# Four result buffers instead of two for the expert tiles of an attention and mixture-of-experts kernel, two of them where routing constants lay

## The chip, the core and the metric

The kernel runs on one core of a Trainium2 chip. The core has TensorE (PE, matrix products), VectorE (DVE), ScalarE (ACT), GpSimd (POOL) and SyncE (SP, which here only issues DMAs); each runs its own list of instructions in order and they meet at semaphores. The metric is the time of one execution on the device in microseconds (us). Before the change it was 508.77 us, the median of 3 runs (508.71 to 512.16). The inputs are two sequences of 1024 tokens with 512 features, in float32.

## What is computed

```python
xn = _layernorm(x, axis=-1)
# s: attention with one head over xn
qkv = jnp.einsum('bsh,oh->bso', hidden_states, w_qkv) + b_qkv
probs = jax.nn.softmax(jnp.einsum('bqh,bkh->bqk', q, k) / scaling, axis=-1)
s = jnp.einsum('bsh,oh->bso', jnp.einsum('bqk,bkh->bqh', probs, v), w_out) + b_out
# g: each token goes through 2 of 8 experts
topk_vals, topk_idx = jax.lax.top_k(logits, 2)
h = jnp.einsum('td,edf->etf', xf, expert_w) + expert_b[:, None, :]
expert_out = jax.nn.silu(h)
combined = jnp.einsum('etf,te->tf', expert_out, full_w.reshape(-1, E)).reshape(B, S, D)
y = x + jnp.einsum('bsd,df->bsf', combined, proj_w) + proj_b
g = silu(norm_w * (y / rms))
x = x + s * g
```

## The kernel before

Every float32 factor is split into a high and a low part, and a product is three matmuls of 128x128 by 128x512: high by high, high by low, low by high (`product`, lines 1425 to 1429). The program runs in this order: the weights of attention are folded; sequence 0 goes through attention while the routing is worked out and the rows are scattered to their experts' slots; then 39 expert tiles of 128 slots each; then the attention of sequence 1, together with the projection, the gate and the outputs of both.

**The expert stage.** A tile i takes these steps. SP loads the rows of two tiles with four DMAs (`load_pair`). DVE transposes a tile into PSUM (`turn`, L1212, tile `tp`). ACT copies that to the high part (`g_split`, L897, `st_h`), DVE subtracts for the low part (`g_low`, L1159, `st_l`). PE multiplies with the weights of the tile's expert (`expert`, 12 matmuls into one of two PSUM banks `ab`). DVE loads the number of the tile's expert (L1283) and adds the expert's bias from `bias_e`, from PSUM to the buffer `yt` (`add_bias`, L1287). ACT applies silu in place (`silu`, L901), and SP stores the buffer to `y_scratch` (`store_y`, L513).

In DVE's list each step i is `add_bias(i)`, `g_low(i+2)`, `turn(i+4)`. So PE's tile i+2 needs the low part that stands behind the bias addition of tile i. `yt` has two halves, used in turn; `add_bias(i)` therefore waits until the store of tile i-2 has landed (semaphore `y_st`). `yt` occupies the bytes that held `so`, the output of the first attention, earlier: so the additions of tiles 0 and 1 wait until the last stores of `so` to `s_scratch` have landed (`so_st`, line 1293).

**The first eight tiles** (`PEEL`) are written out; from tile 8 on a loop runs on each engine. During the first eight tiles the last weights are still being prepared. `SPLITS` is the list of the weights in their order (experts 2, 0, 7, 1, 3, 4, 5, 6, then the projection); the texts count its places from 0. A load of 1 MB (`load_raw`, L369) brings one into one of two buffers; ACT copies its two halves to the high part (`w_high`, L906); POOL (for the first of them DVE) subtracts for the low parts (L679, semaphore `w_lp`). ACT's list in step i is `g_split(i+2)`, `silu(i)`, then `w_high(i+4)` for i below 6, and behind steps 0 and 2 the issue of a load: number 7 (expert 6) and number 8 (the projection). Such an issue waits until the low parts of the load two places earlier are done, since its buffer is free then, and it holds up what stands behind it on ACT. PE's tiles 3 to 6 wait for the low parts of the experts 3 to 6.

SP's list in this stage is: store tile i, store tile i+1, load the rows of tiles i+8 and i+9 once the transposes are far enough. Behind the last tile POOL waits for all stores to `y_scratch` before it gathers the results back.

Of the kernel before, what the change touches and what calls it, by code (L numbers as in the profile page):

```python
# [5 lines left out]
P = 128  # L6
F32 = mybir.dt.float32
# [5 lines left out]
ds = bass.ds  # L13
# [27 lines left out]
def gated_attention_moe(nc, x, w_qkv, b_qkv, w_out_t, b_out, router_w, router_b,  # L41
# [5 lines left out]
    G = T // P  # L47
# [55 lines left out]
    with ExitStack() as ctx:  # L103
# [203 lines left out]
        y_st = sems("y_st", 2)  # L307
# [38 lines left out]
        y_stored = [16 * len(range(h, SLOT_TILES, 2)) for h in range(2)]  # L346
# [99 lines left out]
        def _(sp):  # L446
# [64 lines left out]
            def store_y(i, h):  # L511
                sp.wait_ge(silu_d, i + 1)
                sp.dma_start(y_g[ds(i, 1), :, :].rearrange("a p n -> p (a n)"), yt[:, h, :])\  # L513
                    .then_inc(y_st[h], 16)

            def store_pair(i):
                for h in range(2):
                    store_y(i + h, h)
# [8 lines left out]
            with sp.Fori(PEEL // 4, PEEL // 4 + KC // 2) as i:  # L527
                for n in range(2):
                    for h in range(2):
                        store_y(4 * i + 2 * n + h, h)  # L530
                        k = 4 * i + 2 * n + h - PEEL
                        sp.dma_start(nw1_rows[:, ds(k, 1), :], nw_d[ds(k, 1), :, :].rearrange("a p n -> p a n"))\
                            .then_inc(nw_in, 16)
                    load_next(4 * i + 2 * n + 8, n)
            with sp.Fori(PEEL // 4 + KC // 2, LOOPED // 4) as i:
                for n in range(2):
                    store_pair(4 * i + 2 * n)
                    load_next(4 * i + 2 * n + 8, n)
            store_pair(LOOPED)
            load_next(LOOPED + 8, 0)  # L540
            store_y(LAST, LAST % 2)
# [23 lines left out]
            for q in range(2):  # L565
                sp.wait_ge(y_st[q], y_stored[q])
# [45 lines left out]
        def _(pool):  # L612
# [101 lines left out]
            for q in range(2):  # L714
                pool.wait_ge(y_st[q], y_stored[q])
# [45 lines left out]
        def _(act):  # L761
# [159 lines left out]
            for i in range(PEEL):  # L921
                g_split(i + 2, i % 2)
                silu(i, i % 2)
# [4 lines left out]
            with act.Fori(PEEL // 2, LOOPED // 2) as i:  # L928
                for h in range(2):
                    g_split(2 * i + h + 2, h)  # L930
                    silu(2 * i + h, h)
# [6 lines left out]
            for i in range(LOOPED, SLOT_TILES):  # L938
# [4 lines left out]
                silu(i, i % 2)  # L943
# [63 lines left out]
        def _(dve):  # L1007
# [274 lines left out]
            def add_bias(i, h, first=False):  # L1282
                e = dve.value_load(texp[0:1, ds(i, 1)], min_val=0, max_val=E - 1)  # L1283
                dve.wait_ge(ab_full, U["e", 0] + i + 1)
                if not first:
                    dve.wait_ge(y_st[h], 8 * (i - h))
                vec.tensor_tensor(yt[:, h, :], ab[:, (U["e", 0] + h) % 2, :],  # L1287
                                  bias_e[:, ds(e, 1), :].rearrange("p a n -> p (a n)"), ALU.add).then_inc(ab_read, 1)

            for i in range(PEEL):  # L1290
                if i < 2:

                    dve.wait_ge(so_st[i], 16 + 8 * GB)
                    dve.wait_ge(be_in, 16 * E)
                add_bias(i, i % 2, i < 2)
                g_low(i + 2, i % 2)
                turn(i + 4, i % 4, i // 4 + 1)
            with dve.Fori(PEEL // 4, LOOPED // 4) as i:
                for q in range(4):
                    add_bias(4 * i + q, q % 2)  # L1300
# [8 lines left out]
            for i in range(LOOPED, SLOT_TILES):  # L1309
                add_bias(i, i % 2)  # L1310
# [459 lines left out]
```

## Time and profile before

| | us |
|---|---|
| median of 3 runs | 508.77 |
| lowest, highest run | 508.71, 512.16 |
| the profiled execution | 513.05 |
| its span, first to last instruction | 511.3 |
| around the span | 1.75 |
| TensorE busy in the span | 490.4 (96%) |
| VectorE busy | 301.1 (59%) |
| ScalarE busy | 206.7 (40%) |
| GpSimd busy | 197.6 (39%) |

The rows further below are from the profiled execution; their times count from the start of its span. PE is TensorE, PEld its weight load, DVE VectorE, ACT ScalarE, POOL GpSimd; a q behind the name is the engine's sequencer, which waits and issues DMAs. L1287 is line 1287 of the kernel before. A bracket at the end of a row gives the idle time of the engine ahead of the instruction and what ended it. A busy PE is not PE at its peak, since matmuls overlap. The mean granted clock of TensorE over the span was 0.996.

### The profile page before, as it was taken

The page shows a single profiled execution, that of the slowest core. Times are in us where ns is not written, and L with a number is a line of the kernel's source. Part 1 is how long each engine was busy: PE and PEld are TensorE (multiplying, and loading weights), DVE is VectorE, ACT ScalarE, POOL GpSimd, SP SyncE. Part 2 cuts the span into 40 slices and gives each one's busy share as a digit, 9 for nine tenths or more (in the row PEclk, how much of TensorE's full clock was granted, in tenths as well). Part 3 has the DMA queues.
Part 4 walks back from the last instruction along what each step waited for, and adds up shares of the span by engine and source line. Part 5 has one row for each costly group of instructions (what it writes and reads, how often), then busy time and mean ns, then how long its engine had stood idle before and what let it go on. Part 6 is the DMA issues. An engine that isn't in the chain of part 4 may idle for free.

```text
span 511.3 us, 7307 instructions
## 1 busy us (share of the span) xinstructions
PE 490.4 (96%) x2234; PEld 398.3 (78%) x2235; DVE 301.1 (59%) x454; ACT 206.7 (40%) x300; POOL 197.6 (39%) x286
## 2 busy tenths in 40 slices
PE   4999999999999999679999999999999999999995
PEld 1678787888888888558878888888888888888884
DVE  2556262676221637568888889862584744567452
ACT  1166373152112343554444444422652461525550
POOL 3044310005887841651000000644567863366143
PEclk9999999999999999899999999999999999999999
DMA  8764999902788399867976666898233552232212
GB/s 263 293 227 155 380 381 370 387 15 103 239 302 301 137 281 284 244 202 222 277 226 198 200 193 194 272 292 316 82 107 121 165 186 62 92 114 63 83 39 85
DMA packets 68363, 104.21 MB, mean 204 GB/s; under 512 B 5728, under 2 KB 29808, under 8 KB 68336
## 3 DMA queue, kind: packets, MB, share of 16 engines
q1 hardware_dynamic: 54064, 65.03, 39.9%
q0 software_dynamic: 7360, 25.19, 14.6%
q10 hardware_dynamic: 6912, 13.64, 8.0%
q8 instruction: 16, 0.26, 0.2%
q14 instruction: 11, 0.09, 0.0%
HBM read 60.32 MB, written 43.52 MB: 203 GB/s over the span
## 4 chain that ended last, share of the span: by engine, by line
PE 87%; DMA 6%; DVE 2%; issue 2%; POOL 1%; ACT 1%; DVEq 0%; SPq 0%
PE ab L1427 19%; PE ab L1429 19%; PE ab L1428 19%; PE sc L1427 6%; PE sc L1429 6%; PE sc L1428 6%; PE tp L1433 4%; PE sc L1444 3%; DMA xb<-in_proj_w 2%; DMA s_scratch<-so 2%; PE tp L1478 2%; DMA y_scratch<-yt 1%; DMA raw_o<-in_w_out_t 1%; PE sc L1507 1%; PE ab L1452 1%
## 5 line engine op out<-in xcount | busy, mean ns | idle before, releaser
L685 POOL DMA_INDIRECT y<-y_scratch,pos x32 | 31.2, 974 | 105.2 <-PE ab L1429 90.2
L1427 PE MATMUL ab<-W,st_h 128*128 x156 | 62.2, 399 | 7.5 <-DVE st_l L1159 7.4
L1429 PE MATMUL ab<-W,st_l 128*128 x156 | 61.4, 394 | 0.0
L1428 PE MATMUL ab<-W,st_h 128*128 x156 | 61.3, 393 | 0.0
L668 POOL DMA_INDIRECT rows_scratch<-xb,pos x32 | 31.2, 974 | 52.4 <-DVEq L1155 44.2
L1427 PE MATMUL sc<-xt_h,t_h 128*128 128x512 f32 x128 | 50.2, 393 | 0.0
L1429 PE MATMUL sc<-xt_h,t_l 128*128 128x512 f32 x128 | 49.9, 390 | 0.0
L1428 PE MATMUL sc<-xt_l,t_h 128*128 128x512 f32 x128 | 49.8, 389 | 0.0
L1427 PEld LDWEIGHTS ab<-W,st_h 128*128 128x128 f32 x156 | 29.6, 190 | 16.2 <-issue 10.3
L1220 DVE TENSOR_REDUCE small<-sc 128x1 f32<-128x1024 f32 x16 | 19.6, 1224 | 31.8 <-PE sc L1429 21.7
L1287 DVE TENSOR_TENSOR yt<-ab,bias_e 128x512 f32<-128x512 f32 x39 | 26.8, 686 | 18.8 <-DMA y_scratch<-yt 10.5
L901 ACT ACTIVATE yt<-yt 128x512 f32<-128x512 f32 x39 | 24.7, 632 | 27.1 <-DVE yt L1287 27.1
L897 ACT CAST st_h<-tp 128x512 fp32r<-128x512 f32 x39 | 22.9, 587 | 30.9 <-PE ab L1429 27.8
L1429 PEld LDWEIGHTS ab<-W,st_l 128*128 128x128 f32 x156 | 29.7, 190 | 6.3
L1428 PEld LDWEIGHTS ab<-W,st_h 128*128 128x128 f32 x156 | 29.7, 190 | 6.0
L1052 DVE SCALAR_TENSOR_TENSOR t_l<-ab,tb,t_h 128x512 fp32r<-128x512 f32 x16 | 12.0, 750 | 34.5 <-ACT t_h L797 34.5
L797 ACT ACTIVATE t_h<-ab,tb 128x512 fp32r<-128x512 f32 x16 | 11.0, 690 | 42.2 <-PE ab L1429 40.1
L1429 PEld LDWEIGHTS sc<-xt_h,t_l 128*128 128x128 f32 x128 | 24.0, 188 | 5.0
L1427 PEld LDWEIGHTS sc<-xt_h,t_h 128*128 128x128 f32 x128 | 24.0, 188 | 4.8
L1428 PEld LDWEIGHTS sc<-xt_l,t_h 128*128 128x128 f32 x128 | 24.1, 188 | 4.8
L1212 DVE STREAM_TRANSPOSE tp<-xn 128x512 f32<-128x512 f32 x24 | 26.4, 1102 | 2.4
L1212 DVE STREAM_TRANSPOSE tp<-xg 128x512 f32<-128x512 f32 x23 | 25.3, 1104 | 3.2 <-DMA xg<-rows_scratch 1.0
(258 smaller groups left out, 1216.0 us busy)
## 6 DMA issues: line engine op xcount, KB each, us to landing
rows_scratch<-xn ACTq DMA_DIRECT2D x3, 3328.0 KB, 19.4
y_scratch<-yt SPq DMA_DIRECT2D x39, 256.0 KB, 2.7
xb<-in_expert_w POOLq DMA_DIRECT2D x6, 1024.0 KB
xn<-rows_scratch SPq DMA_DIRECT2D x48, 128.0 KB, 3.0
xg<-rows_scratch SPq DMA_DIRECT2D x44, 128.0 KB
rows_scratch<-xs SPq DMA_DIRECT2D x16, 256.0 KB, 6.1
xb<-rows_scratch SPq DMA_DIRECT2D x16, 256.0 KB, 6.3
x<-in_x SPq DMA_DIRECT2D x16, 256.0 KB, 3.2
```

Source lines behind the costliest of these rows:

```text
L668: pool.indirect_dma_start(slots_d, bass.IndirectOffsetOnAxis(pos[:, g:g + 1], 0), sent_rows[:, g % GB, :], None).then_inc(sent[g % GB], 16)
L685: pool.indirect_dma_start(y[:, q, :], None, y_d, bass.IndirectOffsetOnAxis(pos[:, GB * s + p:GB * s + p + 1], 0))\
L897: nc.scalar.copy(st_h[:, h, :, :], tp[:, h, :, :]).then_inc(g_hi, 1)
L901: nc.scalar.activation(yt[:, h, :], yt[:, h, :], ACT.Silu).then_inc(silu_d, 1)
L1212: vec.transpose(tp[:, q % 2, :, :].rearrange("p c (r s) -> p c r s", r=4), rows[q].rearrange("p (r q c) -> p c r q", r=4, c=KC)).then_inc( ...
L1220: link(vec.tensor_reduce(small[:, at, 0:1], sc[:, n % 2, :, :], AX.XY, ALU.max, negate=True))
L1287: vec.tensor_tensor(yt[:, h, :], ab[:, (U["e", 0] + h) % 2, :], bias_e[:, ds(e, 1), :].rearrange("p a n -> p (a n)"), ALU.add).then_inc(ab ...
L1427: nc.tensor.matmul(dst, lh, rh, start=start, stop=False)
L1428: nc.tensor.matmul(dst, lh, rl, start=False, stop=False)
L1429: return nc.tensor.matmul(dst, ll, rh, start=False, stop=stop)
L1433: last = nc.tensor.transpose(tp[:, h, c, :], src[:, c * P:(c + 1) * P], ident[:, :])
L1444: last = nc.tensor.matmul(sc[:, n // 2, n % 2, :], every_fourth(raw[2][:, c, :], n), raw[3][:, c, :], start=(c == 0), stop=(c == KC - 1))
```

## The change

The constants of the routing (`tri`, `rank8`, `thr`, `slot_i`, 2,784 bytes per partition together) and a new buffer `yt_own` (4,096 bytes) share their bytes; the constants are last read before the expert stage. `yt_own` gives two of now four buffers of results, the old place over `so`, named `yt_so`, the two others. Tile i uses buffer i modulo 4, each buffer has its own semaphore `y_st`, and `add_bias(i)` waits for the store of tile i-4. Tiles 0 and 1 go to `yt_own` and wait for no store; the wait for the last stores of `so` moves to tiles 2 and 3. ACT's loop takes four tiles a turn instead of two. SP and POOL wait for four semaphores ahead of the gathers instead of two.

```diff
-        tri = sb("tri", [P, P])
-        rank8 = sb("rank8", [P, G, E])
-        thr = sb("thr", [P, E, G])
-        slot_i = sb("slot_i", [P, SLOT_TILES, E])
+
+        with ExitStack() as a:
+            tri = sb("tri", [P, P], F32, a)
+            rank8 = sb("rank8", [P, G, E], F32, a)
+            thr = sb("thr", [P, E, G], F32, a)
+            slot_i = sb("slot_i", [P, SLOT_TILES, E], F32, a)
+        yt_own = sb("yt_own", [P, 2, D])
...
-            yt = sb("yt", [P, 2, D], F32, a)
+            yt_so = sb("yt_so", [P, 2, D], F32, a)
+        yt = (yt_own[:, 0, :], yt_own[:, 1, :], yt_so[:, 0, :], yt_so[:, 1, :])
...
-        y_stored = [16 * len(range(h, SLOT_TILES, 2)) for h in range(2)]
+        y_stored = [16 * len(range(h, SLOT_TILES, 4)) for h in range(4)]
...
             for i in range(0, PEEL, 2):
-                store_pair(i)
+                store_pair(i, i % 4)
                 load_next(i + 8, i // 2 % 2)
...
-            for q in range(2):
+            for q in range(4):
                 pool.wait_ge(y_st[q], y_stored[q])
             gather_pair(0)
...
             def silu(i, h):
                 act.wait_ge(ab_read, 2 + U["e", 0] + i + 1)
-                nc.scalar.activation(yt[:, h, :], yt[:, h, :], ACT.Silu).then_inc(silu_d, 1)
+                nc.scalar.activation(yt[h], yt[h], ACT.Silu).then_inc(silu_d, 1)
...
-            with act.Fori(PEEL // 2, LOOPED // 2) as i:
-                for h in range(2):
-                    g_split(2 * i + h + 2, h)
-                    silu(2 * i + h, h)
+            with act.Fori(PEEL // 4, LOOPED // 4) as i:
+                for q in range(4):
+                    g_split(4 * i + q + 2, q % 2)
+                    silu(4 * i + q, q)
...
                 if not first:
-                    dve.wait_ge(y_st[h], 8 * (i - h))
-                vec.tensor_tensor(yt[:, h, :], ab[:, (U["e", 0] + h) % 2, :],
+                    dve.wait_ge(y_st[h], 4 * (i - h))
+                vec.tensor_tensor(yt[h], ab[:, (U["e", 0] + h) % 2, :],
                                   bias_e[:, ds(e, 1), :].rearrange("p a n -> p (a n)"), ALU.add).then_inc(ab_read, 1)
 
             for i in range(PEEL):
-                if i < 2:
-
-                    dve.wait_ge(so_st[i], 16 + 8 * GB)
+                if i == 0:
                     dve.wait_ge(be_in, 16 * E)
-                add_bias(i, i % 2, i < 2)
+                if i in (2, 3):
+
+                    dve.wait_ge(so_st[i - 2], 16 + 8 * GB)
+                add_bias(i, i % 4, i < 4)
                 g_low(i + 2, i % 2)
                 turn(i + 4, i % 4, i // 4 + 1)
```

The instructions of the changed kernel stand in the same order on every engine, apart from ACT's longer loop; what moves is the waits. On DVE, at the start of the expert stage (the addition of tile 0, then the low part of tile 2 and the transpose of tile 4, then tile 1), stood before:

```order
L1212 STREAM_TRANSPOSE tp<-xg 128x512 [waits g_lo,pair_in1] x2
L1283 TENSOR_LOAD texp [waits be_in,so_st0]
L1283 ISA x2
L1287 ISA [waits ab_full]
L1287 TENSOR_TENSOR yt<-ab,bias_e 128x512
L1159 TENSOR_TENSOR st_l<-tp,st_h 128x512 [waits g_hi]
L1212 STREAM_TRANSPOSE tp<-xn 128x512 [waits g_lo,pair_in0]
L1283 TENSOR_LOAD texp [waits be_in,so_st1]
```

and now:

```order
L1216 STREAM_TRANSPOSE tp<-xg 128x512 [waits g_lo,pair_in1] x2
L1287 TENSOR_LOAD texp [waits be_in]
L1287 ISA x2
L1291 ISA [waits ab_full]
L1291 TENSOR_TENSOR yt_own<-ab,bias_e 128x512
L1163 TENSOR_TENSOR st_l<-tp,st_h 128x512 [waits g_hi]
L1216 STREAM_TRANSPOSE tp<-xn 128x512 [waits g_lo,pair_in0]
L1287 TENSOR_LOAD texp
```

The wait for the stores of `so` (`so_st0`, `so_st1`) is gone from the loads of the expert number of tiles 0 and 1. On DVE at tile 2, its addition waited for the store of tile 0 (`y_st0`):

```order
L1283 TENSOR_LOAD texp
L1283 ISA x2
L1287 ISA [waits y_st0,ab_full]
L1287 TENSOR_TENSOR yt<-ab,bias_e 128x512
L1159 TENSOR_TENSOR st_l<-tp,st_h 128x512 [waits g_hi]
```

and there stands now:

```order
L1287 TENSOR_LOAD texp [waits so_st0]
L1287 ISA x2
L1291 ISA [waits ab_full]
L1291 TENSOR_TENSOR yt_so<-ab,bias_e 128x512
L1163 TENSOR_TENSOR st_l<-tp,st_h 128x512 [waits g_hi]
```

The wait for `so` has moved here, and that for tile 0's store has moved on to tile 4. ACT's list in steps 0 to 2 is the same in both kernels but for the buffers' names; in the changed kernel it reads (`wr_in0` and `wr_in1` tell of landed weight loads, `w_lp` of POOL's subtractions, `g_t` of DVE's transposes):

```order
L910 CAST W<-xb 128x1024 [waits wr_in0]
L373 DMA xb<-in_expert_w 128x4x512 [waits w_lp]
L901 CAST st_h<-tp 128x512 [waits ab_full,g_t]
L905 ACTIVATE yt_own<-yt_own 128x512 [waits ab_read]
L910 CAST W<-xb 128x1024 [waits wr_in0]
L901 CAST st_h<-tp 128x512 [waits ab_full,g_t]
L905 ACTIVATE yt_so<-yt_so 128x512 [waits ab_read]
L910 CAST W<-xb 128x1024 [waits wr_in1]
L373 DMA xb<-in_proj_w 128x4x512 [waits w_lp]
L901 CAST st_h<-tp 128x512 [waits ab_full,g_t]
```

Nothing moved here: the split of tile 3 stands behind the issue of load 7, and the split of tile 5 behind the issue of the projection's load.

## Rows read from the trace of the kernel before

**Rows 1.** Stretches: us, busy us (instructions) by engine, PE clock, DMA share, GB/s.

```profile
200.00:229.00 29.00, 21.71 (x85) 16.53 (x83) 16.32 (x21) 15.06 (x21) 15.52 (x7) 0.94 0.81 236
229.00:320.00 91.00, 90.77 (x397) 74.43 (x398) 79.06 (x101) 41.33 (x69) 3.54 (x2) 1.00 0.73 215
320.00:511.00 191.00, 185.78 (x884) 154.78 (x882) 111.88 (x146) 79.90 (x117) 101.75 (x179) 1.00 0.43 139
```

**Rows 2.** Waits, whole span: engine, line <- releaser: us in total, times, longest.

```profile
DVE yt L1287 <- DMA y_scratch<-yt: 10.5, 9, 3.7
PE ab L1427 <- DVE st_l L1159: 7.4, 4, 3.9
```

**Rows 3.** Timeline of PE: start, us, instruction [idle before <-releaser]; tiles 2 to 6.

```profile
209.47 0.49 PE L1427 MATMUL ab<-W,st_h 128*128 x1 [3.85 <-DVE st_l L1159]
...
213.91 0.39 PE L1427 MATMUL ab<-W,st_h 128*128 x1
...
219.75 0.39 PE L1427 MATMUL ab<-W,st_h 128*128 x1
...
222.25 0.39 PE L1429 MATMUL ab<-W,st_l 128*128 x1
225.56 0.49 PE L1427 MATMUL ab<-W,st_h 128*128 x1 [2.93 <-DVE st_l L1159]
```

**Rows 4.** Stretches behind PE's long waits, columns as in rows 1.

```profile
209.40:213.90 4.50, 4.43 (x12) 3.51 (x13) 3.48 (x4) 2.98 (x4) 3.48 (x2) 0.62 0.84 244
213.90:216.80 2.90, 2.90 (x13) 2.06 (x11) 1.29 (x2) 1.21 (x3) 1.30 (x1) 1.00 0.94 295
225.00:230.00 5.00, 3.97 (x16) 3.05 (x17) 3.89 (x5) 3.84 (x6) 2.23 (x1) 1.00 0.26 94
```

**Rows 5.** Chain of waits that ended last, 195 to 235 us: start, us, what.

```profile
198.02 8.97 DMA s_scratch<-so
...
207.01 0.55 DVEq L1283
...
208.04 0.70 DVE yt L1287
...
209.42 5.84 DMA y_scratch<-yt
...
215.45 0.70 DVE yt L1287
216.19 10.43 DMA xb<-in_proj_w
...
227.60 0.59 ACT st_h L897
...
229.04 0.49 PE ab L1427
```

**Rows 6.** Timeline of DVE: the two transposes ahead of the first bias addition.

```profile
202.15 2.14 DVE L1212 STREAM_TRANSPOSE tp<-xg 128x512 f32<-128x512 f32 x2 [0.99 <-DMA xg<-rows_scratch]
```

**Rows 7.** Timeline of ACT: weight copies, the split of tile 2, the issue of load 7.

```profile
201.94 2.00 ACT L906 CAST W<-xb 128x1024 fp32r<-128x1024 f32 x2 [7.61 <-DMA xb<-in_expert_w]
203.85 0.57 ACT L897 CAST st_h<-tp 128x512 fp32r<-128x512 f32 x1
...
208.77 0.39 ACTq L369 DMA_DIRECT2D xb<-in_expert_w  x1
```

**Rows 8.** Timeline of POOL: pairs of subtractions for the low parts of weights.

```profile
203.08 4.69 POOL L679 TENSOR_TENSOR W<-xb,W 128x1024 fp32r<-128x1024 f32 x2 [11.09 <-ACT W L906]
...
217.83 4.82 POOL L679 TENSOR_TENSOR W<-xb,W 128x1024 fp32r<-128x1024 f32 x2 [2.63 <-ACT W L906]
```

**Rows 9.** DMA, five windows: issues (count, KB each, median us to landing); queue (packets, MB, share).

```profile
bias_e<-in_expert_b SPq DMA_DIRECT2D x8, 256.0 KB, 6.9
...
xn<-rows_scratch SPq DMA_DIRECT2D x1, 128.0 KB, 11.3
...
xb<-in_expert_w ACTq DMA_DIRECT2D x1, 1024.0 KB, 10.3
...
xb<-in_expert_w ACTq DMA_DIRECT2D x1, 1024.0 KB, 5.8
...
q10 hardware_dynamic: 78, 0.16, 103.9%
```

The windows are those of issue: 182 to 186.3 us, 195.06 to 195.6, 195.9 to 196.4 and 208.7 to 209.2 us; the queue's row is that of 211.8 to 212.2 us.

More of the change, by code:

```diff
@@ L306, in gated_attention_moe @@
         silu_d = sem("silu_d")
-        y_st = sems("y_st", 2)
+        y_st = sems("y_st", 4)
         nw_in = sem("nw_in")
@@ L512, in store_y, with store_pair @@
                 sp.wait_ge(silu_d, i + 1)
-                sp.dma_start(y_g[ds(i, 1), :, :].rearrange("a p n -> p (a n)"), yt[:, h, :])\
+                sp.dma_start(y_g[ds(i, 1), :, :].rearrange("a p n -> p (a n)"), yt[h])\
                     .then_inc(y_st[h], 16)
-            def store_pair(i):
-                for h in range(2):
-                    store_y(i + h, h)
+            def store_pair(i, h):
+                store_y(i, h)
+                store_y(i + 1, h + 1)
             for i in range(0, PEEL, 2):
-                store_pair(i)
+                store_pair(i, i % 4)
                 load_next(i + 8, i // 2 % 2)
@@ L529, in _ @@
                     for h in range(2):
-                        store_y(4 * i + 2 * n + h, h)
+                        store_y(4 * i + 2 * n + h, 2 * n + h)
                         k = 4 * i + 2 * n + h - PEEL
@@ L536, in _ @@
                 for n in range(2):
-                    store_pair(4 * i + 2 * n)
+                    store_pair(4 * i + 2 * n, 2 * n)
                     load_next(4 * i + 2 * n + 8, n)
-            store_pair(LOOPED)
+            store_pair(LOOPED, 0)
             load_next(LOOPED + 8, 0)
-            store_y(LAST, LAST % 2)
+            store_y(LAST, LAST % 4)
             load_next(ROWS - 1, 1, 1)
@@ L712, in add_x1 @@
                 pool.tensor_tensor(so1[:, j % 2, :], so1[:, j % 2, :], x1[:, j % 2, :], ALU.add).then_inc(o1_done, 1)
-            for q in range(2):
+            for q in range(4):
                 pool.wait_ge(y_st[q], y_stored[q])
@@ L922, in _ @@
                 g_split(i + 2, i % 2)
-                silu(i, i % 2)
+                silu(i, i % 4)
                 if i < LATE - AHEAD:
@@ L927, in _ @@
                     load_next(BY_POOL + 1 + i // 2)
-            with act.Fori(PEEL // 2, LOOPED // 2) as i:
-                for h in range(2):
-                    g_split(2 * i + h + 2, h)
-                    silu(2 * i + h, h)
+            with act.Fori(PEEL // 4, LOOPED // 4) as i:
+                for q in range(4):
+                    g_split(4 * i + q + 2, q % 2)
+                    silu(4 * i + q, q)
             def own_split(i):
@@ L942, in _ @@
                     own_split(i + 2)
-                silu(i, i % 2)
+                silu(i, i % 4)
             def c_split(p):
@@ L1299, in _ @@
                 for q in range(4):
-                    add_bias(4 * i + q, q % 2)
+                    add_bias(4 * i + q, q)
                     g_low(4 * i + q + 2, q % 2)
@@ L1309, in _ @@
             for i in range(LOOPED, SLOT_TILES):
-                add_bias(i, i % 2)
+                add_bias(i, i % 4)
                 if i + 2 < SLOT_TILES:
```

## The prediction

> **What bounds the kernel now.** I read the four long stretches first [rows 1]. From 229 us on TensorE (PE) is busy 90.77 of 91 us, and then 185.78 us up to its last matmul; before 200 us it lacks only the start. In 200 to 229 us it is busy 21.71 of 29 us. So the hole to win from is 7.3 us wide, it lies in the first eight expert tiles, and since PE never waits behind it, a microsecond won there should reach the end whole. The list of waits says the same [rows 2]: PE waits 7.4 us for VectorE (DVE), four times. It also lists 10.5 us in nine waits of the bias addition for its own earlier store; most of these fall in the steady loop, where PE does not wait, so they are worth nothing.
>
> The matmuls show where the 7.4 us lie [rows 3]: 3.85 us ahead of tile 2 (209.47), 2.93 ahead of tile 6 (225.56), 0.47 ahead of tile 7. Eleven steps from 219.75 to 222.25 give 0.227 us a matmul, 2.73 a tile of twelve. Tile 2 took 213.91 - 209.47 = 4.44 us, 1.71 too long: the granted clock was 0.62 there, partly the lower of its two levels (1.2 of 2.4 GHz), after an idle stretch; behind the 2.93 us it stayed at 1.00 [rows 4]. Idle and clock together cost 9 us.
>
> The chain of waits names the causes [rows 5]. The store of the attention output (s_scratch<-so) takes 8.97 us, to 206.99. Only then does DVE load the tile's expert number (207.01) and add the bias of tile 0 (208.04). Its result is stored at 209.42; the store lands 5.84 us later, and so tile 2's addition waits to 215.45. Behind that addition ScalarE (ACT) issues the load of the projection weights at 216.19, which takes 10.43 us. ACT must copy that load before it splits tile 7 (227.60), and tile 7 starts at 229.04. Two links of this chain are the change's business: the store of so and the store of yt. The third, the projection load, is not.
>
> **The change, step by step.**
>
> *Tile 0.* Its result no longer lies where so lies, so the wait for the store goes; the other two conditions are met by then: bias_e was issued before 186.3 and takes some 7 us [rows 9], and tile 0's matmuls end a tile before tile 1's, 205.62 - 2.73 = 202.9. DVE is free after its two transposes, 202.15 + 2.14 = 204.29 [rows 6], so the addition moves from 208.04 to 204.3. The low part of tile 2 follows 0.7 us later, at 205.7 at the latest; tile 1 ends at 209.47 - 3.85 = 205.62. The 3.85 us go, and with them the 1.71 of the clock: tile 2 ends near 208.4 instead of 213.9, 5.5 us earlier.
>
> *Tile 3: what is late next.* ACT splits tile 3 only behind the DMA that loads expert weights number 7 of the list, and this waits until GpSimd (POOL) has finished its pair of subtractions, 203.08 + 4.69 = 207.77 [rows 8]. With the issue (0.39), the copy (about 0.6, as 203.85 [rows 7]) and DVE's subtraction (0.7), tile 3 starts near 209.6 against 213.91. PE waits 1.2 us; 4.3 us of lead are left. Tile 4 follows without a gap, to about 215.1.
>
> *Load 7.* It was issued at 208.77 [rows 7] and can now go at 207.8, 1 us earlier. It took 5.8 us [rows 9]. But tile 0's store, now issued near 206.4, is ahead of it on the same DMA engines: 256 KB at the 295 GB/s of 213.9 to 216.8 [rows 4] are 0.9 us. It lands between 213.6 and 214.5; I take 214.2, beside 214.56 before. Most of the lead ends here.
>
> *Projection load.* ACT issues it behind the copy of load 7, so at 214.2 instead of 216.19, 2.0 us earlier (POOL's condition is its second pair, which can run right behind the first and ends near 207.8 + 4.8 = 212.6). Its duration is the open cost. The two other loads of 1 MB that ACT issues here took 5.8 and 10.3 us [rows 9], and its own row 10.43. It will have the store of tile 2 ahead of it that came behind it before, but also less late traffic from the store of tile 0. I take 9.4, nearer to its own row than to the 8.0 between the other two: it lands at 223.6, 3.0 us before 226.62. From landing to tile 7 the trace has 229.04 - 226.62 = 2.4 us, so tile 7 starts at 226.0. **The sum is 3.0 us.** Both ends: with 10.43 and load 7 at 214.5, tile 7 starts at 227.3, 1.7 us; with 5.8 the load no longer decides. Then tile 6 does: its weights need load 7 (214.2), a copy of 1 us (half of the pair at 201.94 [rows 7]) and POOL's pair of 4.82 [rows 8], so it starts at 220.1 at best and tile 7 at 222.9, 6.1 us earlier. (Tile 5 is split behind that copy too: 214.2 + 1.0 + 0.6 + 0.7 gives 216.6 with the hand-overs, 1.5 us behind tile 4; it ends at 219.3.) An upward bound is the slowest transfer of this stretch, 11.3 us for a quarter of a row pair [rows 9]: tile 7 at 227.9, 1.1 us.
>
> *All else* is free as long as its cover holds. In the loop PE is covered for 90.77 of 91 us and waits on none of the nine store waits. ACT's loop of four tiles drops seven branches, with ACT 45% busy there. The two further semaphores that SP and POOL wait for before the gathers are satisfied with the last stores, as before. Moved addresses (1,312 bytes per partition more) change no instruction. If the loop's cover were gone, its waits would cost up to the 10.5 us listed, but those are removed, not added.
>
> Against the profiled execution (513.05 us, span 511.3) this gives 510.0. The median of the runs shown is 508.77, so I predict 508.77 - 3.0 = **505.8 us**.
>
> **Rivals.**
>
> *The lead is lost again before tile 7 (no change).* If the projection load keeps 10.43 us, PE, done with tile 6 near 222.9, idles until about 227.0, 4.1 us. After 3.85 us the clock fell and cost 1.71; after 2.93 it did not [rows 4]. So 2.0 us are won and 1.7 lost: 0.3 us, 508.5. The profiled execution is also 4.3 us longer than the median, so part of the stalls may not occur in a plain run at all; that too ends here. The Trainium skill ("TensorE: Matmul & The Clock Gate", Part 1) holds that the throttled state is the default and activity lifts it, which agrees with the 0.62 behind the long idle.
>
> *The projection load is fast.* Then POOL's weights for tile 6 decide: 4.5 to 6.1 us, 502.7 to 504.3. For it: load 7 itself took 5.8. Against it: three of the four long transfers here took over 10.
>
> *Slower.* Place: the DMA engines between 206 and 216 us. The stores of tiles 0 and 1 now run beside load 7 instead of behind it. If the engines serve SP's and ACT's queues in turn, both stores are paid by load 7, 2 x 0.9 = 1.8 us; the row pair for tiles 8 and 9 (256 KB in 512-byte pieces, more than 1 us) and the store of tile 2 then come ahead of the projection load. It decides once these push the projection's landing past 226.6, that is from 2.0 us of delay on; with 3 us and the clock's 1.71, tile 7 is late by 1.0 and ends 2.7 us later: about 511.5. Against it stands a row: at 211.8 to 212.2 the ACT queue (q10) had all DMA engines (103.9%), though tile 0's store had been issued on SP's queue (q1) at 209.42 [rows 5, 9]. So in this trace what came first ran first. The Trainium skill ("DMA: Bandwidth & Descriptors", Queues, rings and completion order) says that each DMA engine goes round its queues packet by packet; by that rule this rival is the forecast, 511.5 us. The trace disagrees in this stretch.
>
> *The change doesn't do what it says:* another condition holds the first addition at 208. The load of the expert number starts 0.02 us after the store's landing [rows 5], so hardly.
>
> **How the numbers follow.** Forecast (projection load decides, 1.7 to 4.5 us won): 0.42. Lead lost again (0.3, between 1.7 and -0.5): 0.28. Fast load: 0.17. Slower: 0.11. Not as it says: 0.02. The forecast's own range is 504.3 to 507.1. From 503.6 to 510.0 lie the forecast (0.42), the case of no change (0.28), the slower part of the fast load (0.07) and the milder half of the slower case (0.05): 0.82. One per cent, about what a measurement of this kernel tells from no change, is 5.1 us. Faster by more than that is half of the fast load, 0.09; slower by more (over 513.9) needs both delays and a clock drop longer than any seen, 0.02; within it, 0.89.
>
> **What would show each step.** Tile 0's addition at 204.3 and tile 2 on PE at 205.7 without clock loss (the store of so gone from the chain). Tile 3's split on ACT right behind a load issued at 207.8. Load 7 landing near 214.2, the projection load issued there and landing near 223.6; a PE wait of about 1.2 us ahead of tile 3, 1.5 ahead of tile 5, 1 ahead of tile 6 and 3 ahead of tile 7, with granted clock 1.00. In the chain of waits the store of yt should be missing, and POOL's subtraction and load 7 stand there instead. I am wrong if the projection load takes under 8 us (more won), if the clock falls before tile 7 (nothing won), or if load 7 lands after 215.

## The result, and the profile after

| | before | after |
|---|---|---|
| median, us (runs) | 512.27 (18) | 507.05 (18) |
| lowest, highest run, us | 508.71, 514.81 | 503.95, 511.17 |
| the profiled execution, us | 513.05 | 506.94 |
| its span, us | 511.3 | 505.2 |
| TensorE busy in the span, us | 490.4 (96%) | 487.9 (97%) |

The ratio of the times, after to before, is 0.9918, with a 95% interval of 0.9896 to 0.994: the change wins 4.2 us of 512.27, which is within 1% of no change. Two later comparisons of the same two kernels gave 0.9909 [0.9878, 0.9939] and 0.9955 [0.9929, 0.9981]; the plain mean of the three is 0.9927, or 3.7 us. The 508.77 us of the three runs known ahead was a low draw for the kernel before.

The stretches of the changed kernel that answer to [rows 1] (us; busy us and instructions of PE, PEld, DVE, ACT, POOL; PE clock, DMA share, GB/s):

```profile
200.00:229.00 29.00, 24.68 (x105) 19.23 (x104) 20.62 (x27) 18.20 (x25) 19.06 (x8) 1.00 0.89 258
229.00:320.00 91.00, 91.00 (x404) 75.30 (x403) 80.42 (x102) 41.19 (x69) 2.61 (x3) 1.00 0.74 215
320.00:505.00 185.00, 179.78 (x857) 149.58 (x855) 106.58 (x139) 77.04 (x112) 99.29 (x177) 0.99 0.42 138
```

The hole is where it was, in 200 to 229 us, and has shrunk from 7.3 to 4.3 us. The clock in it is 1.00 instead of 0.94, and in the loop behind it PE is busy for 91.00 of 91 us (90.77 before). What PE waits for there, from the list of waits in answer to [rows 2] (us, times, longest), and the four places in the timeline of PE in answer to [rows 3]:

```profile
PE ab L1432 <- DVE st_l L1163: 2.8, 3, 2.0
PE ab L1432 <- DVE yt_own L1291: 1.5, 1, 1.5
```

```profile
208.01 0.49 PE L1432 MATMUL ab<-W,st_h 128*128 x1 [0.40 <-DVE st_l L1163]
...
214.16 0.50 PE L1432 MATMUL ab<-W,st_h 128*128 x1 [0.42 <-DVE st_l L1163]
218.70 0.50 PE L1432 MATMUL ab<-W,st_h 128*128 x1 [1.49 <-DVE yt_own L1291]
...
223.76 0.49 PE L1432 MATMUL ab<-W,st_h 128*128 x1 [2.03 <-DVE st_l L1163]
```

The wait of 3.85 us ahead of tile 2 is gone. So is that of 2.93 us ahead of tile 6, which came from the store of tile 2: in the kernel before, the addition of tile 4 stood waiting for it (timeline of DVE).

```profile
224.13 0.69 DVE L1287 TENSOR_TENSOR yt<-ab,bias_e 128x512 f32<-128x512 f32 x1 [3.74 <-DMA y_scratch<-yt]
```

Four short waits stand ahead of tiles 3, 5, 6 and 7 now, 4.34 us together, and none is followed by a lower clock. Where the time was won is read from the first matmul of the tiles 0, 8 and 38 (timeline of PE), before and after:

```profile
200.01 0.39 PE L1427 MATMUL ab<-W,st_h 128*128 x1
...
231.87 0.39 PE L1427 MATMUL ab<-W,st_h 128*128 x1
...
314.35 0.39 PE L1427 MATMUL ab<-W,st_h 128*128 x1
```

```profile
199.30 0.39 PE L1432 MATMUL ab<-W,st_h 128*128 x1
...
226.59 0.39 PE L1432 MATMUL ab<-W,st_h 128*128 x1
...
308.19 0.39 PE L1432 MATMUL ab<-W,st_h 128*128 x1
```

From tile 0 to tile 8 it took 31.86 us before and 27.29 now: 4.57 us won. From tile 8 to tile 38, the loop and the last tiles, it took 82.48 and now 81.60, another 0.88 us. 0.7 us were won ahead of tile 0, where no instruction changed, and 0.1 us lost behind tile 38; together that is the 6.1 us between the two spans.

The loop was not covered wholly before: six of the nine waits in [rows 2] lie in it, 3.9 of the 10.5 us, and some of them reached PE. Its busy time hides most of that, since a matmul's record lasts 0.39 us and the next begins 0.23 us behind it, so that a delay of up to 0.16 us leaves no idle time. All four profiled executions with two buffers, of the kernel before and of versions further below, took longer from tile 8 to tile 38 (82.3 to 84.1 us) than the ten with four (81.6 in nine of them, 81.9 in the other).

The chain of waits that ended last, 193 to 235 us (start, us, what), in answer to [rows 5]:

```profile
195.25 9.99 DMA xb<-in_expert_w
...
206.08 5.66 DMA xb<-in_expert_w
211.76 0.38 ACT W L910
...
212.72 0.59 ACT st_h L901
213.33 0.70 DVE st_l L1163
```

Neither the store of `so` nor that of `yt` stands in it any more. Loads 6 and 7 stand there, and behind load 7's copy (L910) the split of tile 5 (L901).

### The profile page after: what moved, and what is told of

It is laid out like the page before. It is cut to its first block, busy times and chain, and to the rows that moved or that the text cites. A ratio compares the mean times of both kernels' runs of the same rounds, so it can differ in the third digit from the quotient of the medians.

```text
span 505.2 us, 7291 instructions
## 1 busy us (share of the span) xinstructions
PE 487.9 (97%) x2234; PEld 397.2 (79%) x2235; DVE 302.2 (60%) x454; ACT 206.7 (41%) x300; POOL 198.0 (39%) x286
## 4 chain that ended last, share of the span: by engine, by line
PE 87%; DMA 4%; DVE 4%; issue 2%; ACT 1%; POOL 1%; DVEq 0%; SPq 0%; ACTq 0%
PE ab L1432 19%; PE ab L1433 19%; PE ab L1434 19%; PE sc L1432 6%; PE sc L1434 6%; PE sc L1433 6%; PE tp L1438 4%; PE sc L1449 3%; DMA xb<-in_expert_w 3%; PE tp L1483 2%; DMA raw_o<-in_w_out_t 1%; PE sc L1512 1%; PE ab L1457 1%; DVE y L1326 1%; PE sc L1515 1%
## 5 line engine op out<-in xcount | busy, mean ns | idle before, releaser
L1432 PE MATMUL ab<-W,st_h 128*128 x156 | 61.1, 392 | 4.3 <-DVE st_l L1163 2.8
L1433 PE MATMUL ab<-W,st_h 128*128 x156 | 60.7, 389 | 0.0
L901 ACT CAST st_h<-tp 128x512 fp32r<-128x512 f32 x39 | 22.9, 588 | 38.3 <-PE ab L1434 31.2
L1163 DVE TENSOR_TENSOR st_l<-tp,st_h 128x512 fp32r<-128x512 f32 x39 | 26.4, 680 | 7.4 <-ACT st_h L901 7.4
L1432 PE MATMUL ab<-v_h,p_h 128*128 128x512 f32 x64 | 25.5, 399 | 0.0
```

The lines of the kernel that those rows point to most:

```text
L901: nc.scalar.copy(st_h[:, h, :, :], tp[:, h, :, :]).then_inc(g_hi, 1)
L1163: vec.tensor_tensor(st_l[:, h, :, :], tp[:, h, :, :], st_h[:, h, :, :], ALU.subtract).then_inc(g_lo, 1)
L1432: nc.tensor.matmul(dst, lh, rh, start=start, stop=False)
L1433: nc.tensor.matmul(dst, lh, rl, start=False, stop=False)
```

## Experiments

The change does two things at once: tile 0's result no longer lies where `so` lies, and there are four buffers instead of two. Theory 1 is that of the prediction: the gain comes from the place (the wait for the store of `so` is gone), and what remains is set by load 7 and the projection's load. Theory 2 is that it comes from the number of buffers. Where an expectation names other theories it says which. Each ratio below is to the kernel before, run beside it on the same chip.

### Two buffers, both off the place of `so`

```diff
-        yt = (yt_own[:, 0, :], yt_own[:, 1, :], yt_so[:, 0, :], yt_so[:, 1, :])
+        yt = (yt_own[:, 0, :], yt_own[:, 1, :], yt_own[:, 0, :], yt_own[:, 1, :])
...
-                    dve.wait_ge(y_st[h], 4 * (i - h))
+                    dve.wait_ge(y_st[(h + 2) % 4], 4 * (i - h) + 16 * (h >= 2))
...
-                if i in (2, 3):
-
-                    dve.wait_ge(so_st[i - 2], 16 + 8 * GB)
-                add_bias(i, i % 4, i < 4)
+                add_bias(i, i % 4, i < 2)
```

> The changed kernel with only two buffers, both in the bytes of the routing constants; each addition waits for the store of two tiles before, as in the kernel before, and no tile lies over so. Theory 1 (the wait for the store of so is what cost, the depth hardly matters, because tile 7 is held by the projection load anyway): tile 2 starts right behind tile 1, tile 7 within 1 us of the changed kernel's 24.5 us behind tile 0; ratio 0.992 to 0.995, at most 1 us behind the changed kernel. Theory 2 (the depth is half of the gain): additions of tiles 2 to 5 wait for stores of 4 to 8 us again, tile 6 or 7 waits over 3 us more on PE; ratio 0.997 or more.

Measured: 509.07 us, ratio 0.9921 [0.9893, 0.9949]. The waits for the stores of two tiles before are back in the list of waits (200 to 240 us), but PE's waits in the first eight tiles stay short, 1.50 us at most (the first two in the timeline of PE):

```profile
DVE yt_own L1291 <- DMA y_scratch<-yt_own: 5.0, 3, 3.2
```

```profile
206.55 0.49 PE L1429 MATMUL ab<-W,st_h 128*128 x1 [0.36 <-DVE st_l L1163]
...
210.74 0.50 PE L1429 MATMUL ab<-W,st_h 128*128 x1 [1.21 <-DVE st_l L1163]
```

By place alone 4.0 us are won (0.0079 x 512.67, the median of the kernel before beside it), as theory 1 says; the changed kernel beside them won 4.7 us (0.9909). From tile 8 to tile 38 its profiled execution took 83.0 us, 1.4 more than the changed kernel's.

### Four buffers, tiles 0 and 1 still over `so`

```diff
-        yt = (yt_own[:, 0, :], yt_own[:, 1, :], yt_so[:, 0, :], yt_so[:, 1, :])
+        yt = (yt_so[:, 0, :], yt_so[:, 1, :], yt_own[:, 0, :], yt_own[:, 1, :])
...
-                if i in (2, 3):
-
-                    dve.wait_ge(so_st[i - 2], 16 + 8 * GB)
+                if i < 2:
+                    dve.wait_ge(so_st[i], 16 + 8 * GB)
```

> The changed kernel with its four buffers in the other order: tiles 0 and 1 lie over so and wait for its store, tiles 2 and 3 take the free bytes. Four buffers, but the first wait stays. Theory 1: PE waits nearly 4 us ahead of tile 2 with the lower clock behind it (tile 2 takes 4.4 us); only the link from tile 0's store to the issue of the projection load goes, worth about 1 us since that issue then waits for load 7 and GpSimd's second pair (214.6 to 215.2 instead of 216.2): ratio 0.997 to 0.999. Theory 2 (depth is half of the gain): 2.9 us before tile 6 go too, ratio 0.993 to 0.995.

Measured: 510.28 us, ratio 0.9943 [0.9914, 0.9971]: 2.9 us, as theory 2 had it; theory 1's range begins where the interval ends. The chain shows the store of `so` again, and then both loads. The store took 7.81 us here, not 8.97 as in [rows 5], and the wait ahead of tile 2 was 2.76 us with the clock at 1.00 behind it, not nearly 4 us with a lower one as theory 1 had it; so part of the distance to theory 1 may be this execution's shorter store. The last wait of PE, ahead of tile 7, is followed by a lower clock (both waits in the timeline of PE, then stretches, columns as above):

```profile
198.52 7.81 DMA s_scratch<-so
...
208.18 5.78 DMA xb<-in_expert_w
...
214.68 9.65 DMA xb<-in_proj_w
```

```profile
208.88 0.50 PE L1431 MATMUL ab<-W,st_h 128*128 x1 [2.76 <-DVE st_l L1163]
...
226.74 0.50 PE L1431 MATMUL ab<-W,st_h 128*128 x1 [2.92 <-DVE st_l L1163]
```

```profile
225.00:230.00 5.00, 3.26 (x10) 2.66 (x11) 3.88 (x5) 3.46 (x6) 4.53 (x2) 0.80 0.35 113
230.00:235.00 5.00, 5.00 (x20) 3.98 (x19) 3.38 (x6) 1.81 (x4) 0.20 (x1) 0.85 0.55 164
```

So each half wins more than half of the gain alone, 4.0 and 2.9 us, and both together 4.7, not 6.9: by the medians the halves overlap, though the intervals, some 1.5 us to either side, do not settle it. The chain gives the reason: the waits for `so` and for tile 0's store lie in series in it [rows 5], and taking either away lets PE run until load 7 and the projection's load stop it.

### The projection's copies later

If the projection's load is what is late next, PE should not have to wait for it: tile 7 needs no weights of the projection, it only stands behind their copy on ACT. Here ACT copies them in steps 6 and 7 instead of 4 and 5.

```diff
-                if i < LATE - AHEAD:
+                if i < 4:
                     w_high(i + AHEAD)
+                elif i >= 6:
+                    w_high(i + 2)
```

> The changed kernel with ScalarE's two copies of the projection weights moved from steps 4 and 5 to steps 6 and 7, behind the splits of tiles 8 and 9; the loads are issued as before. Theory (tile 7 is held by the landing of the projection load, through ScalarE's order alone): the 2.0 us that PE waits ahead of tile 7 go and nothing takes their place before the loop, so 2 us less than the changed kernel, ratio to the kernel before 0.987 to 0.989. Rival (tile 7 is held by something else that ends at about the same time, such as DVE's additions behind stores): tile 7 gains under 0.5 us, ratio as for the changed kernel, 0.991 to 0.993.

Measured: 505.21 us, ratio 0.9838 [0.9799, 0.9876] from six runs, better than expected and faster than both kernels. The wait ahead of tile 7 is gone, though its profiled execution was the longest of the six (507.45 us): load 7 took 8.91 us there (chain), tile 5's split stood behind its copy (PE's wait in the timeline), and the clock fell behind that wait (stretch).

```profile
205.27 8.91 DMA xb<-in_expert_w
```

```profile
216.60 0.79 PE L1434 MATMUL ab<-W,st_h 128*128 x1 [3.68 <-DVE st_l L1165]
```

```profile
215.00:220.00 5.00, 3.40 (x8) 2.73 (x9) 4.02 (x5) 3.33 (x6) 4.67 (x2) 0.50 0.92 299
```

The same edit to ACT's list in the kernel before:

> The kernel before, with only ScalarE's two copies of the projection weights moved from steps 4 and 5 to 6 and 7. Theory (the buffers and the projection copy hold the same tiles one behind the other, so neither gives its full worth alone): the bias additions of tiles 4 and 5 still wait for the stores of tiles 2 and 3, which land with the projection load, so tiles 6 and 7 hardly move; ratio 0.996 to 1.000. Rival (the projection copy is the one bottleneck and the buffers are beside the point): as much as it gave on the changed kernel, about 3.5 us, ratio 0.993.

Measured: 511.45 us, ratio 0.9993 [0.9961, 1.0025]. That is the theory's range, and the rival's 0.993 is outside the interval. The chain of its profiled execution is held by three stores, so the copy was not what limited it:

```profile
197.92 9.71 DMA s_scratch<-so
...
210.06 5.91 DMA y_scratch<-yt
...
217.55 7.87 DMA y_scratch<-yt
```

And in the version with two buffers off the place of `so`:

> Two buffers, both in the free bytes (as in the run own_two), and the late copies of the projection. Theory (with the projection copy out of the way it is the depth that pays): the addition of tile 5 waits for the store of tile 3, which lands with the projection load, so tile 7 stays where it was: ratio 0.990 to 0.993, some 3 us behind proj_late. Rival (depth is worth nothing anywhere): ratio 0.983 to 0.986, as proj_late.

Measured: 510.47 us, ratio 0.9963 [0.9935, 0.9992]: the rival is refuted, and the theory's range is just missed too. With this edit two buffers are some 2.6 to 6.4 us behind four (0.9963 against 0.9838 above and 0.9913 further below, each on another chip and beside its own runs of the kernel before); without it they were 0.6 us behind (0.9921 against 0.9909), less than the intervals can tell from nothing. The number of buffers, worth little in the change as made, is worth more once the projection's copy is out of the way; how much more is not settled, and part of it lies in the loop (84.1 us from tile 8 to tile 38, against 81.6).

### Shorter stores

```diff
+            def store_short(i):
+                sp.wait_ge(silu_d, i + 1)
+                sp.dma_start(y_g[i, :, 0:32], yt[i][:, 0:32]).then_inc(y_st[i], 16)
...
-                store_pair(i, i % 4)
+                if i < 4:
+                    store_short(i)
+                    store_short(i + 1)
+                else:
+                    store_pair(i, i % 4)
```

> The changed kernel with the results of tiles 0 to 3 stored only in their first 32 of 512 columns (the rest of these rows is set to zero much earlier, at the start of the first attention's output): 0.94 MB less on the DMA engines while loads 7 and 8 are in flight. First come, first served (what the trace of before suggested): load 7 keeps about 5.7 us, the projection load, with 0.5 to 0.75 MB less ahead of it, lands 2 to 3 us earlier; with tile 7 no longer held, 1.5 to 2 us below the changed kernel, ratio 0.987 to 0.989. Queues served in turn: load 7 itself is 1 to 2 us shorter as well, and tile 6 moves too: ratio 0.983 to 0.986. DMA traffic of the stores doesn't matter: ratio 0.991.

Not shown are the DMA that sets the rows to zero and SP's wait for it. This kernel leaves out 480 of the 512 columns of the results of these tiles.

Measured: 506.0 us, ratio 0.989 [0.9846, 0.9934]. The interval reaches into the ranges of all three theories, so the time doesn't choose among them. Load 7 took 5.50 us (5.66 in the changed kernel): in these two executions the stores of tiles 0 and 1 cost it 0.16 us at most, not the 0.6 to 0.9 of the prediction. The projection's load took 7.46 us (9.57), but in two other executions of the changed kernel it took 6.5 and 8.9, so what the later stores cost it is not shown.

### More edits on the version with late copies

The splits of tiles 3 and 5 go ahead of load 7's issue and copy, and PE fetches the expert's number ahead of its wait for the low parts:

```diff
-                g_split(i + 2, i % 2)
+                if i not in (1, 3):
+                    g_split(i + 2, i % 2)
                 silu(i, i % 4)
                 if i < 4:
-                    w_high(i + AHEAD)
+                    w_high(i + AHEAD) if i != 2 else g_split(5, 1)
+                    if i == 2:
+                        w_high(6)
...
+                if i == 0:
+                    g_split(3, 1)
...
-                    pe.wait_ge(*lows_done(SPLITS.index(i)))
-                expert(i, i % 2)
+                    lows = lows_done(SPLITS.index(i))
+                expert(i, i % 2, lows)
```

> The changed kernel with the late copies of the projection (as in the run proj_late) and two more moves: ScalarE splits tile 3 ahead of the issue of load 7 and tile 5 ahead of the copy of load 7, and TensorE fetches the expert's number before it waits for that expert's low parts instead of behind it. Theory (what is left ahead of tiles 3, 5 and 6 is order, not work): the profiled waits of 0.4, 0.4 and about 1 us of the changed kernel go, the wait of 3.7 us that the run proj_late showed ahead of tile 5 moves to tile 6, which the low parts of load 7 hold; 1 to 2 us below proj_late, ratio 0.980 to 0.982. Rival (the DMA queues set the pace, so that every order waits for the same landings): no more than 0.3 us below proj_late, ratio 0.983 to 0.985.

Measured: 506.7 us, ratio 0.9898 [0.9862, 0.9935]: a miss for the theory and for the rival. But for 0.49 us ahead of tile 3, the small waits were gathered ahead of tile 6, where GpSimd's low parts decide, and there the clock fell (timeline of PE, then the stretch):

```profile
219.65 0.69 PE L1439 MATMUL ab<-W,st_h 128*128 x1 [2.62 <-POOL W L683]
```

```profile
220.00:225.00 5.00, 5.00 (x16) 3.90 (x16) 1.58 (x2) 0.59 (x1) 0.00 (x0) 0.68 1.10 267
```

Was that scatter? The two versions were run once more, with the changed kernel and with a fourth version beside them:

> The changed kernel once more, beside the other three of this call. All theories: ratio to the kernel before 0.989 to 0.994, as in its two earlier comparisons (0.9918 and 0.9909). Its profile shows either small waits ahead of tiles 3, 5, 6 and 7 (0.4, 0.4, 1.5 and 2.0 us), or, if the row pair of tiles 2 and 3 takes over 14 us to land again, one wait of about 4 us ahead of tile 2.

> The changed kernel with ScalarE's two copies of projection weights two steps later, once more, to settle whether it beats the version with three further edits. Theory 1 (the further edits merge small waits into one long wait, which costs clock): ratio 0.983 to 0.987, below the next run of this call. Theory 2 (the two versions are equal and the first comparison was scatter): ratio 0.986 to 0.990, equal to the next run within the intervals.

> The version with late projection copies, with tiles 3's and 5's row splits ahead of the seventh load's issue and copy, and with the expert number fetched ahead of the wait for the low parts, once more. Theory 1 (merged waits cost clock): ratio 0.988 to 0.992, with a wait of over 2.5 us ahead of tile 6 and a granted clock under 0.8 behind it. Theory 2 (equal): ratio 0.986 to 0.990.

> The version of the run before, and one of the eight halves of low parts that GpSimd makes for the expert weights (2.4 us each) is made by VectorE, so that ScalarE's wait for GpSimd ahead of the seventh load ends about 1.2 us earlier and GpSimd is done 2.4 us earlier with the last pair. Theory (GpSimd's pairs set tile 6): the wait ahead of tile 6 falls by 1.2 to 2.4 us, to under 1.4, the clock stays at 1.00, ratio 0.980 to 0.985. Rival (the landing of the seventh load is set by the traffic on the DMA engines, not by when it is issued): the load lands when it did, the wait stays at about 2.6 us, ratio 0.988 to 0.990.

The fourth version takes one half of load 5's low parts off GpSimd's list (the waits that count these halves change with it; they are not shown):

```diff
-            for m in range(BY_VEC, LATE):
+            for m in [m for m in range(BY_VEC, LATE) if m != 3]:
...
                 g_low(i + 2, i % 2)
+                if i == 0:
+                    w_low(3)
```

Measured, the four beside one another:

| version | us | ratio | interval |
|---|---|---|---|
| changed kernel | 508.8 | 0.9955 | 0.9929 to 0.9981 |
| late copies | 507.56 | 0.9913 | 0.9883 to 0.9944 |
| three further edits | 508.84 | 0.9948 | 0.9919 to 0.9978 |
| and one half on DVE | 509.74 | 0.9948 | 0.9917 to 0.998 |

All four lie above every range that was expected of them, the changed kernel too (0.9955 against 0.989 to 0.994), so the order among them is what can be read. The changed kernel's profiled execution has the small waits, as expected: 0.99, 1.39 and 1.56 us ahead of tiles 5, 6 and 7, with the clock at 1.00. Late copies are 0.4% ahead of the changed kernel here, with overlapping intervals, and were 0.7% ahead the first time (0.9838 against 0.9909), with intervals that don't overlap: about half a per cent, if the two comparisons are averaged. The further edits show no gain over the changed kernel. Theory 1 of these expectations has the sign right, and the intervals of late copies and further edits overlap, so more than the sign is not settled.

The fourth version's theory failed in the time. Its profiled execution, the shortest of its twelve (504.45 us), looks as the theory wanted: a short wait ahead of tile 6 (timeline of PE), and the clock at 1.00 from 200 to 230 us.

```profile
218.89 0.49 PE L1443 MATMUL ab<-W,st_h 128*128 x1 [1.17 <-POOL W L683]
```

That of the third version shows what the same list of instructions becomes when load 7 lands late: GpSimd's last pair begins late (chain), and behind PE's wait of 4.16 us for it the clock is low (stretch).

```profile
205.94 8.95 DMA xb<-in_expert_w
...
216.04 4.70 POOL W L683 x2
```

```profile
220.80:225.00 4.20, 4.13 (x11) 3.30 (x12) 1.33 (x2) 0.29 (x1) 0.00 (x0) 0.59 1.02 265
```

That the longer executions of the fourth version go this way too is argued, not shown; its mean granted clock over its twelve runs, 0.9948, is as low as the third version's 0.9947. GpSimd was in any case not what held load 7: it was issued 5.77 us behind the start of tile 0, against 5.71 in the third version, in both right behind the copy of load 6, which had just landed.

### The changed kernel once more

> The changed kernel itself, unedited, as the yardstick for the other kernels of this series, which share its chip and its runs of the kernel before. My theory: the profiled gain was won in the first eight expert tiles (tile 0 to tile 8 in 27.3 us instead of 31.9, so 4.6 us), and the ratio comes out near 0.992 again. If the profiled difference was mostly a luckier start (0.7 us ahead of the expert stage), the ratio should come nearer to 0.997.

Measured: 508.63 us, ratio 0.9909 [0.9878, 0.9939], near the first comparison's 0.9918. Its profiled execution (span 509.1) has the wait ahead of tile 2 that the change was to take away, from another cause: the last quarter of the rows of tiles 2 and 3 took 14.62 us to land (chain, then timelines of SP and PE):

```profile
192.20 14.62 DMA xg<-rows_scratch
206.96 0.55 DVEq L1287
```

```profile
194.45 5.92 SPq L480 DMA_DIRECT2D xn<-rows_scratch  x4
200.42 2.30 SPq L504 DMA_DIRECT2D s_scratch<-so  x1
```

```profile
210.25 0.49 PE L1432 MATMUL ab<-W,st_h 128*128 x1 [3.91 <-DVE st_l L1163]
```

In the changed kernel's execution shown first, the same four issues of SP took 1.80 us:

```profile
193.02 1.80 SPq L480 DMA_DIRECT2D xn<-rows_scratch  x4
```

Why they took 5.92 here is open. So an execution can lose at tile 2 what the change wins there; a gain read from one profiled execution is one draw.

## Why the prediction was right, point by point

The forecast was 505.8 us, 3.0 below the median known then, in a range of 503.6 to 510.0, and most likely within 1%. Measured were 507.05 and 4.2 us won. The base was 3.5 us low (508.77 of three runs, 512.27 of 18), and the gain 1.2 us short by the ratio (2.2 by the medians' difference, 5.2); the two errors partly cancel, and that the time itself came within 1.3 us is to that extent luck.

**Tile 0 and tile 2: right.** The addition of tile 0 was forecast 4.3 us behind the start of tile 0 on PE (8.0 before) and came 3.10 us behind it, earlier because DVE did not wait again for the rows of tiles 2 and 3 (0.99 us in [rows 6]); tile 2 followed 5.44 us behind that start (5.7 forecast, 9.45 before) with no wait and no loss of clock. The timeline of DVE, which now runs from the transposes of [rows 6] straight into the addition:

```profile
200.37 2.13 DVE L1216 STREAM_TRANSPOSE tp<-xg 128x512 f32<-128x512 f32 x2
202.40 0.68 DVE L1291 TENSOR_TENSOR yt_own<-ab,bias_e 128x512 f32<-128x512 f32 x1
```

**Tile 3: right in kind, too long.** Its split stands behind load 7's issue on ACT, as forecast, and this waited for GpSimd's pair (201.27 + 4.78 = 206.05, timeline of POOL, below). PE waited 0.40 us, not 1.2, since load 5 landed earlier than in [rows 7] (its copy began 0.83 us behind tile 0's start, against 1.93), and with it GpSimd's pair [rows 8].

```profile
201.27 4.78 POOL L683 TENSOR_TENSOR W<-xb,W 128x1024 fp32r<-128x1024 f32 x2 [9.97 <-ACT W L910]
```

**Load 7: the term that was mis-sized.** Forecast to land 14.2 us behind the start of tile 0, it landed at 211.74, 12.44 behind it. Of the 1.75 us, 1.0 is its earlier issue, which followed from load 5's earlier landing (luck: nothing changed ahead of tile 0), and 0.6 the price set for tile 0's store, which was not paid: the load took 5.66 us (5.8 in [rows 9]). The prediction added the store's time to the load's, as if the DMA engines had nothing to spare. But while load 7 was under way in the kernel before they moved 1.37 MB, 237 GB/s on average, and in the changed kernel 1.67 MB in about the same time, 295 GB/s: there was room for SP's additional 0.29 MB (0.62 against 0.33).

```profile
206.08 0.38 ACTq L373 DMA_DIRECT2D xb<-in_expert_w  x1
...
211.77 0.38 ACTq L373 DMA_DIRECT2D xb<-in_proj_w  x1
...
221.36 1.05 ACT L910 CAST pw_h<-xb 128x1024 fp32r<-128x1024 f32 x1 [4.84 <-DMA xb<-in_proj_w]
```

**The projection's load: right.** It was issued right behind load 7 and took 9.57 us (9.4 forecast). From its landing to tile 7 it took 2.4 us again (221.34 to 223.76). So tile 7 came 24.46 us behind tile 0, 1.53 earlier than the 25.99 forecast, and nearly all of that is load 7's 1.75. The other waits: 0.42 ahead of tile 5 (1.5 forecast), 1.49 ahead of tile 6 (1 forecast; PE fetches the expert's number only behind GpSimd's pair, which ended at 217.65, and began 1.05 us later; with the fetch moved ahead it began 0.13 us behind the pair, at 220.87 behind 216.04 + 4.70, in the third version's second execution), 2.03 ahead of tile 7 (3 forecast).

**All else free: wrong by 0.9 us, to the good.** The prediction put the store waits in the loop at nothing, as PE's busy time suggested. No wait for `y_scratch` is left on DVE, and from tile 8 to tile 38 PE is 0.88 us faster (82.48 to 81.60, above). Nor do most of the 10.5 us of these waits lie in the loop, as the prediction says: six of the nine do, but 6.6 of the 10.5 us lie in the first eight tiles, 3.74 of them in the wait behind which PE stood ahead of tile 6.

**The rivals.** In the execution shown the projection's load decides tile 7, so the forecast's case holds there; 4.57 us is at its edge to the case where GpSimd's weights decide, and ahead of tile 6 these did cost 1.49 us. The slower rival priced the rows of two tiles at 256 KB, but they are four DMAs of 128 KB [rows 9], 512 KB; and the argument set against it, that what comes first runs first, does not hold in every execution. The duration of load 7 in all fourteen profiled executions, what SP's queue moved while it was under way, and the duration of the projection's load, from the view of DMA issues and queues:

| | load 7, us from issue to landing | SP's queue meanwhile, MB | projection's load, us |
|---|---|---|---|
| tiles 0 and 1 over `so`: before, with late copies, four buffers | 5.8, 5.8, 5.8 | 0.33, 0.36, 0.34 | 10.4, 8.3, 9.6 |
| tiles 0 and 1 off `so`: changed kernel, three executions | 5.7, 8.1, 7.1 | 0.62, 1.02, 1.03 | 9.6, 6.5, 8.9 |
| two buffers off `so`; with late copies | 6.0, 8.0 | 0.66, 1.12 | 8.7, 5.5 |
| late copies, twice | 8.9, 7.8 | 1.33, 1.13 | 5.4, 5.7 |
| with three further edits, twice; and one half on DVE | 6.1, 9.0, 5.7 | 0.66, 1.42, 0.83 | 7.6, 7.2, 6.8 |
| short stores | 5.5 | 0.34 | 7.5 |

In the three executions where the additions of tiles 0 and 1 wait for `so`, the load is never long; in the ten others with full stores it is over 7 us in six. In these six SP's queue moved over 1 MB while the load was under way, in all others 0.83 MB or less. A longer load also meets more of SP's work, so this does not by itself say which is the cause. It is what the rival would lead one to expect: load 7 shares the engines with SP's stores and rows. What the queues had (queue, kind: packets, MB, share of the 16 engines), first in the changed kernel from 208.5 to 211.5 us, then with late copies from 211.5 to 214, where load 7's landing was still to come, at 214.19:

```profile
q10 hardware_dynamic: 379, 0.74, 72.8%
q1 hardware_dynamic: 235, 0.27, 25.2%
```

```profile
q1 hardware_dynamic: 686, 0.44, 104.3%
q10 hardware_dynamic: 25, 0.05, 10.3%
```

In the second, ACT's queue (q10) had 25 of load 7's 528 packets left, and the load landed only 2.7 us later, while SP's queue (q1) moved 686; rows issued at 208.33 landed at 212.86, ahead of the load issued at 205.27. The Trainium skill ("DMA: Bandwidth & Descriptors", Queues, rings and completion order) says that each engine goes round its queues packet by packet. The trace agrees in so far as neither queue waits for the other to finish, but the shares are far from even in either stretch; whether the turns were uneven or the last packets lay with a few engines it does not tell, since it lists queues and not engines. The rival's time did not come. In the changed kernel's three executions the projection's load is shorter where load 7 is longer, the two together 15.2, 14.6 and 16.1 us. Why an execution goes one way or the other, no run tells.

**The clock.** Over all runs the mean granted clock was 0.9930 for the kernel before (87 runs of the later comparisons) and 0.9972 for the changed kernel (42 runs). Of 510 us that is 2.1 us, near the 1.71 that the prediction read from tile 2's length. If all of it was time lost, some half of the gain is clock; that is an estimate, since a low clock costs nothing while PE waits.

## What to carry to other kernels

When one wait in a chain is removed, follow the chain to what is late next and price that: here PE was 6.1 us ahead of the kernel before at tile 6 (19.41 against 25.55 us behind tile 0), and 4.6 at tile 8. Two edits that each cut the same chain need not add up, and an edit that does nothing alone (the late copies: 0.07%) can be worth half a per cent once the waits ahead of it are gone. A stage in which PE's records show no idle time can still have lost some, as the loop here; compare the starts of its tiles. Where DMA queues are full, one profiled execution is one draw of several; look at the same transfer in more than one before a theory rests on its duration.

## What the runs showed that was not expected

The same 1 MB load took between 5.5 and 9.0 us, and a quarter of the rows of two tiles up to 14.62, in kernels whose SP and ACT issue the same transfers in the same order (but for the shorter stores).

A wait's length alone did not tell whether the clock falls: behind 2.92 us it was 0.80 and behind 2.62 us 0.68 (above), yet behind 2.76 us (above) and behind 2.93 us in the kernel before it stayed at 1.00 [rows 4]. Behind none of the waits up to 2.03 us in the changed kernel did it fall. So several short waits cost less clock here than one of their sum did, and gathering them was no gain.
